# Attention on pairs of heads: 64-row score tiles, four value column tiles, masks off TensorE, one PSUM ring

**Profile.** How to read it: one execution, slowest core, us unless ns; L and a number is a source line. 1 busy time by engine, 2 the same in 40 slices (tenths; PEclk the granted TensorE clock), 3 DMA queues, 4 the chain that set the end, 5 groups by cost and what they waited for, 6 DMA issues and landing times. The chain is left out here.

```text
span 3004.7 us, 51442 instructions
## 1 busy us (share of the span) xinstructions
PE 2843.1 (95%) x14432; PEld 1634.1 (54%) x14433; DVE 1567.4 (52%) x3986; ACT 1186.8 (39%) x2498; POOL 605.1 (20%) x818
## 2 busy tenths in 40 slices
PE   5999999999999999999999999998299999999994
PEld 3555555555555555555555555555166666666663
DVE  5666666666766676666667666665312122222211
ACT  0545544444544454444454454544022222222221
POOL 1101111221131121022112112212222222222221
PEclk8999999999999999999999999998599999999997
DMA  1000001000000100000010001003322222222224
GB/s 53 8 8 1 1 8 36 9 22 22 22 22 17 36 14 24 15 23 29 8 36 16 22 29 50 16 21 108 125 41 45 45 45 46 46 46 46 44 45 134
DMA packets 77762, 104.02 MB, mean 35 GB/s; under 512 B 7968, under 2 KB 72352, under 8 KB 76896
## 3 DMA queue, kind: packets, MB, share of 16 engines
q0 software_dynamic: 25824, 35.01, 6.9%
q1 hardware_dynamic: 51632, 62.04, 6.7%
q10 hardware_dynamic: 80, 4.19, 0.4%
HBM read 56.78 MB, written 52.83 MB: 36 GB/s over the span
## 5 line engine op out<-in xcount | busy, mean ns | idle before, releaser
L687 DVE TENSOR_REDUCE maxima<-S 128x1 f32<-128x512 f32 (+3 forms) x1536 | 802.2, 553 | 343.8 <-PE S L1105 197.5
L534 ACT ACTIVATE shared<-S 128x512 f32<-128x512 f32 (+3 forms) x1536 | 695.1, 490 | 554.0 <-PE S L1125 538.3
L1139 PE MATMUL OB<-shared,V 128*32 128x512 f32 (+3 forms) x3072 | 644.6, 500 | 0.0
L1122 PE MATMUL S<-QTm,KT 128*128 128x512 f32 (+3 forms) x1536 | 601.5, 432 | 7.9 <-issue 7.7
L1102 PE MATMUL S<-KT,QT 128*128 128x512 f32 (+3 forms) x1536 | 555.9, 400 | 18.2 <-DVE maxima L687 12.7
L1416 PE MATMUL S<-shared,xT 128*128 x1088 | 514.7, 596 | 1.2 <-DVE work L1373 0.7
L1102 PEld LDWEIGHTS S<-KT,QT 128*128 128x128 f32 x1536 | 297.7, 194 | 271.2 <-DVE maxima L687 208.8
L414 POOL CAST Qa<-shared 128x256 fp32r (+1 forms) x128 | 47.7, 400 | 1603.9 <-PE S L1092 1558.5
L1122 PEld LDWEIGHTS S<-QTm,KT 128*128 128x128 f32 x1536 | 301.3, 197 | 126.4 <-ACT shared L534 93.7
L1373 DVE TENSOR_TENSOR work<-work,S 128x512 f32<-128x512 f32 x136 | 93.5, 687 | 469.9 <-PE S L1416 469.9
L1318 POOL DMA_INDIRECT sums<-rows x136 | 211.3, 1554 | 598.2 <-DVE rows L1380 571.6
(11 more groups left out here) (170 smaller groups left out, 2567.7 us busy)
## 6 DMA issues: line engine op xcount, KB each, us to landing
rows<-routed SPq DMA_DIRECT2D x136, 129.0 KB, 2.0
shared<-x SPq DMA_DIRECT2D x8, 1024.0 KB, 5.6
sums<-shared SPq DMA_DIRECT2D x8, 1024.0 KB, 4.5
xin<-x SPq DMA_DIRECT2D x15, 512.0 KB, 4.0
shared<-gate_w SPq DMA_DIRECT2D x2, 2048.0 KB, 8.6
shared<-linear_w SPq DMA_DIRECT2D x4, 1024.0 KB, 6.1
shared<-gate_w SPq DMA_DIRECT2D x1, 3072.0 KB, 9.7
sums<-rows POOLq DMA_INDIRECT x136, 3.8
```

What stands on the lines that cost most here:

```text
L534: act.activation(probs[:, u % 4, lo:hi], S2[n % 3][:, lo % 512:(hi - 1) % 512 + 1], ACT.Exp, scale=float(HD) ** -0.5).then_inc(s_e, 1)
L687: dve.tensor_reduce(maxima[:, j, qt, piece:piece + 1], bank[:, 0:n], AX.X, ALU.max).then_inc(s_s1r, 1)
L1122: last = pe.matmul(bank[:, at:end], KT[par][:, kt * P:(kt + 1) * P], QTm[par][j][:, lo:hi], start=True, stop=not diagonal)
L1139: last = pe.matmul(OB[q:q + 32, lo - h * 512:512], V[par][:, kt, j], probs[:, (2 * kt + j) % 4, lo:hi], start=(kt == 0), stop=(kt == HALF ...
```

**Old kernel.**

| | before |
|---|---|
| median of three runs | 3007.95 us |
| span of the profiled execution | 3004.7 us |
| TensorE busy (matmul) | 2843.1 us (95%) |
| VectorE busy | 1567.4 us (52%) |
| ScalarE busy | 1186.8 us (39%) |
| GpSimd busy | 605.1 us (20%) |

**Reference program.**

```python
x = x + attention(layernorm(x))                 # per sequence
    q, k, v = (x @ qkv_w + qkv_b)               # 16 heads, 16 features each
    logits = where(key > query, -inf, q @ k.T) / sqrt(16)
    out = softmax(logits) @ v
    return out @ out_w + out_b
x = x + routed_ffn(layernorm(x))                # top 2 of 8 experts
    weights = top-2 of softmax(rmsnorm(x) @ router_w), renormalised, times a scale per expert
    out = sum over chosen experts e: weight_e * ((gelu(x @ gate0_e) * (x @ gate1_e)) @ linear_e)
```

**Modification.** The two heads of a pair lie in one tile of 128 rows, and their score matmuls take rows 0 to 47 (49) and 64 to 111 (113) of the array. The masks leave TensorE: for the maxima VectorE adds a bf16 mask while it reduces, for the exponentials GpSimd zeroes the diagonal block of the probabilities. The value products use four column tiles, with the query tiles 0, 3, 4, 7 in one half and 1, 2, 5, 6 in the other. All scores, transposes and projections go through one ring of three double PSUM banks in a fixed order; the value sums have two banks. A pair takes twelve steps in place of sixteen, and the probabilities a ring of three tiles. Key and query copies are ScalarE's. The expert stage has other bank names. The core of the diff:

```diff
-        S2 = [pb(f"S2_{i}", 512) for i in range(3)]
-        S1 = [pb(f"S1_{i}", 512) for i in range(3)]
-        TB = pb("TB", 512)
-        OB = pb("OB", 512)
+        RING = [pb(f"ring{i}", 1024) for i in range(3)]
+        OB = [pb(f"OB{i}", 512) for i in range(2)]
...
+        MAX_PIECES = [(qt, 0) for qt in (7, 6, 5, 4)] + [(qt, 1) for qt in (7, 6, 5, 4)] + [(qt, 0) for qt in (3, 2, 1, 0)]
+        EXP_PIECES = [(kt, h) for kt in range(NT) for h in range(kt // HALF, 2)]
+        SCORED_BY = (2, 4, 5, 6, 8, 9, 11, 12, 12, 12, 12, 12)
+        VALUES_AT = {0: 6, 1: 7, 3: 0, 5: 1, 7: 2, 9: 3, 10: 4, 11: 5}
+        OUTPUT_AT, QUERIES_AT, KEYS_AT, SHIFTED_AT = 3, 6, (9, 11), 10
...
+        def slot_uses(s):
+            uses, c = [], 0
+            for u in range(STEPS):
+                uses += [("max", n) for n in range(c, SCORED_BY[u])] + [("exp", u)]
+                c = SCORED_BY[u]
...
+                def mask(b, flags, s, kt):
+                    hold(s_act, Use(b, flags, s, "exp", EXP_PIECES.index((kt, kt // HALF))).taken)
+                    diagonal = probs[kt % 3][:, :, kt * P:(kt + 1) * P]
+                    pool.affine_select(out=diagonal, in_=diagonal, compare_op=ALU.is_ge, fill=0.0, base=0,
+                                       pattern=[[0, 2], [1, P]], channel_multiplier=-1).then_inc(s_mask, 1)
...
-                    dve.tensor_reduce(maxima[:, j, qt, piece:piece + 1], bank[:, 0:n], AX.X,
-                                      ALU.max).then_inc(s_s1r, 1)
+                    scores = scores_pair(use.bank, n)
+                    dve.wait_ge(s_filled, use.filled)
+                    if hi < (qt + 1) * P:
+                        dve.tensor_reduce(maxima[:, :, qt, piece], scores, AX.X, ALU.max).then_inc(s_dve, 1)
+                        return
+                    dve.sem_inc(s_dve_passed, 1)
+                    for j in range(2):
+                        last = dve.tensor_tensor_reduce(
+                            out=masked[:, c % 3, j, 0:n], in0=scores[:, j], in1=later_key[:, 4 * P - n:], scale=1.0,
+                            scalar=LOWEST, op0=ALU.add, op1=ALU.max, accum_out=maxima[:, j, qt, piece:piece + 1])
+                    last.then_inc(s_dve, 1)
...
-                def copy_k(n, bank, par, half):
-                    dve.wait_ge(s_round, n + 1)
-                    dve.tensor_copy(KT[par][:, half * 512:(half + 1) * 512], bank[:]).then_inc(s_k, 1)
+                def copy_turned(use, dst):
+                    act.wait_ge(s_filled, use.filled)
+                    act.activation(dst[:], use.bank[:], ACT.Copy).then_inc(s_act, 1)
...
-                    last = pe.matmul(bank[:, 0:n], QT[par][j][:, qt * P:(qt + 1) * P], KT[par][:, lo:lo + n],
-                                     start=True, stop=not diagonal)
-                    if diagonal:
-                        last = pe.matmul(bank[:, n - P:n], identb[:], mask_qk[:], start=False, stop=True)
+                    pe.wait_ge(use.free_sem, use.free)
+                    for j in range(2):
+                        r = slice(j * ROWS, j * ROWS + PRODUCTS)
+                        last = pe.matmul(use.bank[:, j * 512:j * 512 + hi - lo], QT[par][r, qt * P:(qt + 1) * P],
+                                         KT[par][r, lo:hi], start=True, stop=True)
+                    last.then_inc(s_filled, 1)
...
+                def values(g, par, kt, taken):
+
+                    pe.wait_ge(s_act, taken)
+                    pe.wait_ge(s_mask, g * NT + kt + 1)
...
+                    for n in range(2):
+                        for half in range(2):
+                            runs = query_runs(half, kt)
+                            if n >= len(runs):
+                                continue
+                            first, end, pick = runs[n]
+                            for j in range(2):
+                                q = 32 * (2 * half + j)
+                                tiles = pick(probs[kt % 3][:, j].rearrange("p (t n) -> p t n", n=P))
+                                last = pe.matmul(OB[par][q:q + 32, first * P:end * P], V[par][:, kt, j], tiles,
+                                                 start=(kt == 0), stop=(kt == (7, 6)[half]))
```

More of the change, by code:

```diff
@@ L109, in preln_attention_then_routed_ffn @@
         turned_all = shared[:, NT * 7 * D:NT * 8 * D].rearrange("p (c s) -> p c s", c=DC)
-        probs = shared[:, 8 * TILES:10 * TILES].rearrange("p (n s) -> p n s", s=S)
+        probs = [shared[:, (8 + n) * TILES:(9 + n) * TILES].rearrange("p (j s) -> p j s", j=2) for n in range(2)]
+        probs.append(sb("probs", [P, 2, S]))
         xres = shared[:, 10 * TILES:11 * TILES].rearrange("p (t d) -> p t d", t=NT)
@@ L230, in piece_keys @@
[L230 to L242, removed]
@@ L255, in h_turned_at @@
         def h_turned_at(s, u):
[L256 to L268, removed]
+            return u - 4 if s == 6 and 4 <= u < 4 + HALF else None
@@ new lines, in preln_attention_then_routed_ffn @@
+        ROUTER_AT, RANK_AT = (6, 9), (7, 8)
+        def slot_uses(s):
[3 more added lines that the diff above has]
+                c = SCORED_BY[u]
+                if u == OUTPUT_AT:
+                    uses.append(("o", 0))
+                for name, at in (("aturn", attn_turned_at), ("xturn", x_turned_at), ("hturn", h_turned_at),
+                                 ("qkv", projected_at), ("add", added_at)):
+                    if at(s, u) is not None:
+                        uses.append((name, at(s, u)))
+                if (s, u) == ROUTER_AT:
+                    uses.append(("logits", 0))
+                if (s, u) == RANK_AT:
+                    uses.append(("rank", 0))
+                if u == QUERIES_AT:
+                    uses.append(("qt", 0))
+                if u == KEYS_AT[0]:
+                    uses.append(("kt", 0))
+                if u == SHIFTED_AT:
+                    uses.append(("qm", 0))
+                if u == KEYS_AT[1]:
+                    uses.append(("kt", 1))
+            return uses
@@ new lines, in preln_attention_then_routed_ffn, with taken, count_uses @@
+        BY_ACT = ("exp", "qt", "kt", "qm", "xturn", "aturn", "hturn")
+        def taken(s, name, before, behind):
+            if name in ("aturn", "hturn", "add", "logits", "rank") or name == "o" and s == 0:
+                return before
+            if name in ("xturn", "qkv") or name in ("max", "qm") and s == PAIRS - 1:
+                return behind
+            return behind or not (name in ("qt", "kt") and s >= PAIRS - 2)
+        def count_uses(keys, last):
+            table, counts, last = {}, {"pe": 0, "act": 0, "dve": 0}, list(last)
+            for place, key, on in keys:
+                if not on:
+                    continue
+                engine = "act" if key[-2] in BY_ACT else "dve"
+                free = last[place % 3]
+                counts["pe"] += 1
+                counts[engine] += 1
+                table[key] = (place % 3, counts["pe"], engine, counts[engine], free)
+                last[place % 3] = (engine, counts[engine])
+            return table, counts, last
@@ new lines, in preln_attention_then_routed_ffn @@
+        ENDING = [("act", n - 2) for n in range(3)]
+        SEQUENCES, COUNTS, ENDINGS = {}, {}, {}
+        for flags in ((False, True), (True, True), (True, False)):
+            full = [(s,) + use for s in range(PAIRS) for use in slot_uses(s)]
+            assert len(full) % 3 == 0, len(full)
+            SEQUENCES[flags], COUNTS[flags], ENDINGS[flags] = count_uses(
+                [(place, key, taken(key[0], key[1], *flags)) for place, key in enumerate(full)], ENDING)
+            assert not flags[1] or [(e, n - COUNTS[flags][e]) for e, n in ENDINGS[flags]] == ENDING
@@ new lines, in preln_attention_then_routed_ffn @@
+        first = [use for m in range(HALF) for use in (("xturn", m), ("qkv", 2 * m), ("qkv", 2 * m + 1))]
+        first += [("kt", 0), ("kt", 1), ("qt", 0)] + [("max", c) for c in range(STEPS)]
+        first += [("qm", 0), ("qt", 1), ("kt", 2), ("kt", 3)]
+        FIRST, FIRST_COUNTS, end = count_uses(
+            [(place - len(first) + 33, use, True) for place, use in enumerate(first)], ENDING)
+        assert [(e, n - FIRST_COUNTS[e]) for e, n in end] == ENDING and len(first) <= 33
+        final = [("o", 0)] + [(name, m) for name in ("aturn", "add", "hturn") for m in range(HALF)]
@@ new lines, in preln_attention_then_routed_ffn, with before_sequence @@
+        final += [("logits", 0), ("rank", 0)]
+        FINAL, FINAL_COUNTS, _ = count_uses(
+            [(place, use, True) for place, use in enumerate(final)],
+            [(e, n - COUNTS[True, False][e]) for e, n in ENDINGS[True, False]])
+        SKIPPED = {e: COUNTS[False, True][e] - COUNTS[True, True][e] for e in ("pe", "act", "dve")}
+        RING_SEMS = {"act": s_act, "dve": s_dve}
+        def before_sequence(engine, b):
+            if isinstance(b, int) and b == 0:
+                return FIRST_COUNTS[engine]
```

(185 more changed lines are left out.)

859 lines of the change are left out of this document (394 added, 465 removed).

**Predicted.** TensorE was taken to bound the attention stage before, VectorE after. VectorE's 18.5 us, most of ScalarE's 5 and 2 to 3 of waits give 25 to 26 us a pair, saving 378 us: 2630 us, range 2470 to 2810.

**Outcome.** Run time went up by 2.3%.

The change made the kernel slower: 3077.22 us (3071.95 to 3081.21) beside 3008.06 us, a ratio of 1.0229 with a 95% interval of 1.0214 to 1.0243. The prediction was 2630 us.

A forecast was written before the change was run, and what follows sets the result against it.

The forecast's parts named there:

- That TensorE bounds the stage and the change takes about 12 us a pair from it: Attention stage, TensorE: side-by-side scores save 6.5 us, dropped masks 1.3, four value tiles about 4; some 12 us per pair.
- 6.5 for them: TensorE's scores in the attention stage: 24 of about 0.27 us go when two heads share the array, 6.5 us per pair.
- That VectorE then takes over, with 18.5 us a pair: Attention stage, VectorE: reductions stay about 12.7 us, key and query copies leave; of 21.2 us per pair about 18.5 stay.
- That a pair takes 25 to 26 us: Attention stage: VectorE's 18.5 us, most of ScalarE's last 5 us, 2 to 3 us of waits; saves about 5.9 us per pair.
- The slower case, at 3115 us: Attention stage: 64-row tiles do not overlap, every shared-ring turn waits for mask and slowest reader; 33 us per pair, chance 0.09.
- GpSimd's masks: Attention stage: waits for these masks, together with hand-offs, were to add 2 to 3 us per pair.

**Why the prediction was wrong.**

**The main cause.** The prediction priced TensorE's steps at the full clock, because the kernel before was granted 0.99 of it. With two heads' scores side by side on 64-row tiles TensorE was granted only 0.74 in the attention stage: 1.2 GHz for about half of the time. A 512-column pair of scores then took 0.79 us in place of 0.50, and eight transposes 1.97 in place of 1.09. With the 64-row tiles alone undone (keys padded with zeros, about twice the streaming for the scores, ScalarE copying more), the clock was 0.97 and the kernel took 2896.56 us: 181 us less than with the change, and 3.7% less than before it. With every 64-row score step simply done twice, the clock was 0.91 and the kernel took 2981.86 us, 95 us less than with the steps done once. A kernel that gets faster when its scores are computed two times has lost its time to the clock, not to the amount of work.

Why the clock falls is not shown. Three ways to give TensorE more to stream (padding, doubling, matmuls that nobody reads) each raised it. The time that TensorE waits does not decide it alone: in 1268 us from the middle of the stage it had no matmul in flight for 176 us with the change, at a clock of 0.74, and for 188 us with the zero-padded keys, at 0.97.

**That TensorE bounds the stage and the change takes about 12 us a pair from it.** The direction was right, the size was not. Two heads' scores end 0.50 us after their start at the full clock, as one head's did before (0.47 to 0.48), and four value tiles side by side take 1.06 us, as two did (1.05). But in the third pair of a sequence the time with a matmul in flight went only from 34.06 to 28.73 us, at a clock of 0.87. An estimate for the full clock comes from two copies of that pair in one run: one took 32.1 us with 8.3 us at 1.2 GHz (clock 0.87), the other 37.2 us with 20.1 us (0.73). So each us at 1.2 GHz cost 0.43 us (5.1 / 11.7), and at the full clock the pair would take 28.5 us. A third copy, 34.2 us at 0.80, fits (34.4 by this). With 3.4 us without a matmul, as in both copies, that leaves 25.1 us of matmuls: 9 us less than before, not 12. With the 64-row tiles undone this pair took 31.9 us at the full clock, so by the estimate the tiles are worth 3.4 us, where the prediction had 6.5 for them.

**That VectorE then takes over, with 18.5 us a pair.** This is the step that failed. VectorE's work was foreseen well: 671.55 us of the 1268 are 17.3 us a pair, and a reduction with the mask costs what one without costs (687 and 686 ns for 512 columns). But VectorE was busy for only 53% of that stretch, and TensorE stayed on the path: the same pair of a sequence took 32.1 us at a clock of 0.87 and 37.2 us at 0.73, the same product of time and clock within 3%. By the estimate TensorE stays ahead even at the full clock, with 25.1 us of matmuls in that pair beside 20.15 us of VectorE.

**That a pair takes 25 to 26 us.** Measured: 32.66 us. What it would be at the full clock can only be estimated. With 24 extra matmuls in each pair, written to a bank that nobody reads, the clock was 0.95 and a pair took 31.24 us; another 24 added 4.8 us to the third pair of a sequence, at the full clock. If the first 24 cost as much, taking 4.8 us off gives an estimate of 26.4 us. The 0.43 us from above gives 25.3 us: 52% of 32.66 us at 1.2 GHz are 17.0 us, which cost 7.4. Both are near the forecast, and by them the clock is 400 to 470 us, about all of the miss of 447 us. That the forecast would come out at the full clock is in part luck: it was added up from VectorE's and ScalarE's steps with TensorE hidden behind them, and TensorE is what sets the time of a pair.

**The slower case, at 3115 us.** It was given 0.09, with 33 us a pair, near the 32.66 measured, and named two causes: that the tiles would not overlap, and that each turn of the shared ring of PSUM banks would wait. The first did not happen. Waits did grow: TensorE was without a matmul for 4.5 us a pair, in place of 0.5. But with the zero-padded keys it waited as long and the kernel was faster than before the change, and adding work to TensorE without touching the ring gained time. That this case came near the measured time is luck.

**GpSimd's masks.** Each takes 0.41 us. TensorE's weight loads for the value products waited for them 32.7 us of the 1268, 0.8 us a pair; they were not what bounded the stage.

The Trainium skill, in "TensorE: Matmul & The Clock Gate", section "A second HAM failure mode: psum-queue depth-cycling", describes a kernel that cycles through PSUM banks, lets TensorE idle briefly between groups of matmuls, and so swings between the two clocks. The trace agrees in part: TensorE waits 0.2 to 0.6 us at a time for VectorE's reductions of a ring bank, and the granted clock goes between 1.00 and 0.50 all through the stage; but with the zero-padded keys TensorE waited as long in sum, through the same ring, and the clock was 0.97.

What stays open: what makes the clock fall, and whether a deeper ring or a different order of the steps would keep it up with the 64-row tiles done once. Neither was tried. The kernel with zero-padded keys also has fewer changes between 64 rows and the whole array than the changed kernel. By the estimate above the time of these changes is not why it is faster, as at the full clock the pair with 64-row tiles would be the shorter one (28.5 and 31.9 us); whether they help to make the clock fall is not known. Its gain over the run with doubled scores (85 us) is not split between that, the shape of the tiles and the clock (0.97 and 0.91).

**What to carry to other kernels.**

When TensorE's work is cut by packing its array, its other steps cannot be priced at the clock it had while the array was full: ask too what the stage takes if every remaining matmul runs at half the clock. If a cut on TensorE brings no time, read the granted clock by stage first; one run that does the cheap step twice tells a clock loss from a dependency. Here the cheaper array tiles were worth less than a full clock, and the wasteful zero-padded form was the faster one.

**What the runs showed of the hardware that was not expected.**

A change between 64-row matmuls and whole-array ones costs about 0.12 us each way: in the kernel before, cutting the scores to the 64 rows that hold data, with the masks left on the whole array between them, made the kernel 20% slower (3624.67 us); the clock of 0.92 in place of 0.99 has a part in that. The Trainium skill, in "TensorEngine Tiling (Array Packing)", section "Key Properties", says that changing the tiling mode drains the engine; the trace agrees, with 0.44 us from a score to its mask where whole-array scores had 0.31, and 0.16 us from the mask to the next score where they had 0.04.

Matmuls with zero weights whose sums nobody reads raised the clock of the stage from 0.76 to 0.95 and made the kernel 77 us faster than the same kernel without them (one run of the latter).

The share of time with a matmul in flight did not tell the clock: 86% of the middle of the stage at 0.74 with the change, 85% at 0.97 with the zero-padded keys, and 99.7% at 0.92 with the scores of the kernel before cut to 64 rows.
